# Mamba and expert layers: moving the first four-tap projection, and splitting the wait for the weights

**Trace summary.** The page is one execution under the profiler, slowest core; times in us unless marked ns, Lnnn a source line. Parts: engine busy times, 40 slices in busy tenths (PEclk is TensorE's granted clock), DMA queues, the critical chain, the costliest instruction groups (busy, mean ns, idle before and its releaser), DMA issues. The chain is left out here.

```text
span 2616.3 us, 41617 instructions
## 1 busy us (share of the span) xinstructions
PE 2155.8 (82%) x12906; PEld 1596.8 (61%) x12906; DVE 1882.6 (72%) x2557; ACT 1946.2 (74%) x3638; POOL 1971.9 (75%) x1394
## 2 busy tenths in 40 slices
PE   3777667988889888889888888888888898788994
PEld 1555545666666666567666566666665666667763
DVE  2999987778777787787877787777777778775211
ACT  4888766887787878888778878778778877776342
POOL 2999889777978778886878768787788868795312
PEclk8889787998999989989899889999889988999897
DMA  4444435656566656566556655665566665665662
GB/s 144 154 156 167 133 131 198 199 190 187 186 208 204 186 190 193 183 209 190 183 188 205 186 186 176 211 205 180 188 202 192 198 189 176 200 199 175 199 199 70
DMA packets 325644, 478.42 MB, mean 183 GB/s; under 512 B 32024, under 2 KB 207408, under 8 KB 325424
## 3 DMA queue, kind: packets, MB, share of 16 engines
q1 hardware_dynamic: 317232, 458.97, 55.2%
q0 software_dynamic: 8192, 16.79, 2.0%
HBM read 445.82 MB, written 29.83 MB: 182 GB/s over the span
## 5 line engine op out<-in xcount | busy, mean ns | idle before, releaser
L1085 POOL TENSOR_TENSOR state<-state,rows_bc 128x1024 f32<-128x1024 f32 x512 | 1204.6, 2359 | 171.2 <-DVE last L1265 148.8
L654 PE MATMUL y_acc<-ident,state 128*128 128x128 f32 x4096 | 589.9, 291 | 187.5 <-POOL state L1085 187.4
L654 PEld LDWEIGHTS y_acc<-ident,state 128*128 128x128 f32 x4096 | 499.8, 151 | 240.0 <-POOL state L1085 219.0
L1257 DVE TENSOR_TENSOR_SCAN state<-decay,last,drive 128x512 f32<-128x512 f32 x400 | 501.0, 1274 | 103.1 <-ACT decay L841 39.9
L1257 DVE TENSOR_TENSOR_SCAN state<-decay,drive 128x512 f32<-128x512 f32 x400 | 477.3, 1215 | 72.1 <-ACT decay L841 55.8
L1074 POOL TENSOR_TENSOR drive<-dtu,rows_bc 128x512 f32<-128x512 f32 x288 | 367.6, 1277 | 95.5 <-DMA rows_bc<-bc_rows 92.6
L793 PE MATMUL scratch<-xsT,w 128*128 128x128 f32 x2704 | 413.4, 299 | 0.0
L793 PEld LDWEIGHTS scratch<-xsT,w 128*128 128x128 f32 x2704 | 347.0, 201 | 92.7 <-issue 92.7
L829 ACT ACTIVATE decay<-dt,a_neg 128x512 f32<-128x512 f32 x512 | 361.9, 713 | 18.0 <-POOL dt L1092 17.4
L1234 DVE TENSOR_TENSOR drive<-dtu,rows_bc 128x512 f32<-128x512 f32 x512 | 349.2, 682 | 4.4 <-DMA rows_bc<-bc_rows 1.4
L1279 DVE TENSOR_TENSOR hg<-scratch,g_act 128x512 f32<-128x512 f32 x184 | 125.6, 683 | 242.0 <-PE scratch L793 226.3
(11 more groups left out here) (153 smaller groups left out, 2992.7 us busy)
## 6 DMA issues: line engine op xcount, KB each, us to landing
rows_bc<-bc_rows SPq DMA_DIRECT2D x512, 512.0 KB, 4.3
w<-in_W SPq DMA_DIRECT2D x522, 256.0 KB
xs<-x_sorted SPq DMA_DIRECT2D x184, 64.0 KB, 3.9
y_sorted<-ys SPq DMA_DIRECT2D x88, 128.0 KB, 3.7
rows_bc<-in_W SPq DMA_DIRECT2D x30, 256.0 KB
xn<-in_x SPq DMA_DIRECT2D x8, 512.0 KB, 6.8
res<-in_x SPq DMA_DIRECT2D x8, 512.0 KB, 6.3
out<-x SPq DMA_DIRECT2D x8, 512.0 KB, 5.2
```

The source lines that it names most:

```text
L654: mm = pe.matmul(y_acc[:, i, h * P:(h + 1) * P], state[:, k % 4, h, i * P:(i + 1) * P], ident[:], start=False, stop=(n == N - 1), is_trans ...
L1085: pool.tensor_tensor(state[:, k % 4], state[:, k % 4], rows_bc[:, row(q, k), 1:2, :].to_broadcast([P, NH, CH]), ALU.mult).then_inc(product ...
L1257: dve.tensor_tensor_scan(state[:, k % 4, h, :], decay, drive, last[:, n, h:h + 1] if s % NC else 0.0, ALU.mult, ALU.add).then_inc(scan_rea ...
```

**Starting point.**

| of the profiled execution (2617.99 us, span 2616.3 us) | |
|---|---|
| TensorE busy | 2155.8 us, 82% |
| VectorE busy | 1882.6 us, 72% |
| ScalarE busy | 1946.2 us, 74% |
| GpSimd busy | 1971.9 us, 75% |
| mean granted clock of TensorE | 0.899 |
| product with C (L1085), 512 times | 2359 ns each |
| `in_u` matmuls (L684), 512 times | 254.6 us busy, 644 ns each |
| emptying of `u` (L946), 64 times | 672 ns at the median |
| x load, issue to landing | 6.8 us at the median |
| end of issue of the forward direction's weights | 9.02 us |
| tap products (L1403), from 16.18 us | 3.84 us for both directions |
| first statistics (L1225), first projection (L684) | 19.94 us, 31.95 us |

**Reference program.**

```python
xn = layernorm(x) * gamma + beta
def mamba(x):                        # once on xn, once on xn reversed in time
    u, z = split(x @ in_w.T)         # 256 + 256 features
    u = silu(causal_conv(u, conv_w, 4 taps) + conv_b)
    dt_low, Bm, Cm = split(u @ xproj_w.T)      # 8, 16, 16
    dt = softplus(dt_low @ dt_w.T + dt_b)
    h[t] = exp(dt * A) * h[t-1] + dt * Bm * u   # 16 states per feature
    y = (h * Cm).sum(states) + u * D
    return (y * silu(z)) @ out_w.T
x1 = layernorm(x + x + forward + backward)
# experts: top 2 of 8, y = (silu(x1 @ W1 + b1) * (x1 @ W0 + b0)) @ W2 + b2
out = layernorm(x1 + sum of the two, weighted)
```

**Patch.** The first half of `u` moves from local step 0 to local step 14 of the segment before that, and so is emptied in step 15. The second half stays in step 1. The waits that guard `uc` at its emptying change with that: the first half waits for the copy of `uc` into `dtu0` (`uc0_ready`), the second for the product on GpSimd (`dtu_ready`). At the start, `mamba_loads` keeps four loads; the weights of each direction get a semaphore of their own. The tap products on VectorE come after the first statistics, and the exponentials of `a_log` on ScalarE just ahead of the first emptying of `u`. `prio` joins the loads of the experts.

```diff
--- before.py
+++ after.py
@@ -47,9 +47,10 @@
 
 
 FINISH = {2: ("turn", 0), 3: ("turn", 1), 5: ("out", 0)}
-PREPARE = {0: ("u", 0), 1: ("u", 1), 3: ("z", 0), 4: ("z", 1), 8: ("xdbl", 0), 10: ("dt", 0), 11: ("dt", 1)}
+PREPARE = {0: ("u", 1), 3: ("z", 0), 4: ("z", 1), 8: ("xdbl", 0), 10: ("dt", 0), 11: ("dt", 1)}
 GATE, SESSION, ROWS_OUT, SOFT, SUM, SKIP, ODD = 1, 6, 10, 12, 13, 13, 14
 B_TURN, DTU_TURN = 9, 15
+EARLY_U = 14
 NEXT_TURN = {29: 0, 30: 1, 45: 2, 46: 3}
 ROUTE = {12: ("best", 0), 13: ("comb", 0)}
 ROUTE_TILES = {10: [("x1T", 0), ("x1T", 1)], 11: [("logits", 0)], 13: [("rank", 0)]}
@@ -130,6 +131,8 @@
     if local in PREPARE:
         name, i = PREPARE[local]
         tiles.append((name, (seg + 1) // NSEG, (seg + 1) % NSEG, i))
+    if local == EARLY_U:
+        tiles.append(("u", (seg + 2) // NSEG, (seg + 2) % NSEG, 0))
     if local == B_TURN:
         tiles.append(("bT", *following_of(seg), 0))
     if local == DTU_TURN:
@@ -238,6 +241,7 @@
         elif e[0] == "spread":
             NORM_NO[b, e[2]] = len(NORM_NO)
 TILE_AT = {(e[0], b + e[1], e[2]): n for (b, e), n in TILE_NO.items() if e[0] in ("fold", "g", "h")}
+TILE_AT.update({("u", b + e[1], *e[2:]): n for (b, e), n in TILE_NO.items() if e[0] == "u"})
 TILE_AT.update({("mix", b + e[1], e[3]): n for (b, e), n in TILE_NO.items() if e[0] == "mix"})
 
 
@@ -432,6 +436,7 @@
 
 
         mamba_loaded, ffn_loaded = sem("mamba_loaded"), sem("ffn_loaded")
+        way_loaded = [sem(f"way_loaded_{i}") for i in range(2)]
         x_loaded, res_loaded, rows_ready, stored = (sem(n) for n in ("x_loaded", "res_loaded", "rows_ready", "stored"))
         a_ready, one_ready, pad_ready = sem("a_ready"), sem("one_ready"), sem("pad_ready")
         stats_ready, var_ready, log_ready, root_ready = sem("stats_ready"), sem("var_ready"), sem("log_ready"), sem("root_ready")
@@ -495,11 +500,12 @@
             return state[:, i].rearrange("p h t -> p (h t)").rearrange("p (e t) -> p e t", t=TAPS)
 
         mamba_loads = [
-            (ident[:], a["ident"]), (flip[:], a["flip"]), (prio[:], a["prio"]),
+            (ident[:], a["ident"]), (flip[:], a["flip"]),
             (gamma[:], a["gamma"].rearrange("(p o) -> p o", o=1)), (beta[:], a["beta"].rearrange("(p o) -> p o", o=1)),
         ]
+        way_loads = []
         for i, d in enumerate(DIRS):
-            mamba_loads += [
+            way_loads += [[
                 (in_z[:, i, :], a[d + "in_w"][:, DI:2 * DI]),
                 (state[:, 2 + i, 0, 0:DI], a[d + "in_w"][:, 0:DI]),
                 (taps(i), a[d + "conv_w"].rearrange("(o e) t -> o e t", o=1).to_broadcast([P, DI, TAPS])),
@@ -511,9 +517,9 @@
                 (out_w[:, i], a[d + "out_w"].rearrange("(h p) d -> p h d", p=P)),
                 (xproj[:, i, :, BC:XR], a[d + "xproj_w"][:, 0:R].rearrange("(h p) r -> p h r", p=P)),
                 (xproj[:, i, :, 0:BC], a[d + "xproj_w"][:, R:R + BC].rearrange("(h p) r -> p h r", p=P)),
-            ]
+            ]]
         ffn_loads = [
-            (wg[:], a["Wg"]), (bg[:], a["bg"].rearrange("(o e) -> o e", o=1).to_broadcast([P, E])),
+            (prio[:], a["prio"]), (wg[:], a["Wg"]), (bg[:], a["bg"].rearrange("(o e) -> o e", o=1).to_broadcast([P, E])),
         ]
         raw_loads = [
             (b1[:], a["b1"].rearrange("p e j -> p (e j)")), (b0[:], a["b0"].rearrange("p e j -> p (e j)")),
@@ -546,6 +552,9 @@
             sp.dma_start(xn[:], x_rows[0]).then_inc(x_loaded, 16)
             for dst, src in mamba_loads:
                 sp.dma_start(dst, src).then_inc(mamba_loaded, 16)
+            for i in range(2):
+                for dst, src in way_loads[i]:
+                    sp.dma_start(dst, src).then_inc(way_loaded[i], 16)
             sp.dma_start(res[:], x_rows[0]).then_inc(res_loaded, 16)
             for dst, src in ffn_loads:
                 sp.dma_start(dst, src).then_inc(ffn_loaded, 16)
@@ -679,6 +688,9 @@
                         mm = pe.transpose(bank[:, j * P:(j + 1) * P], xn[:, (BLK - 1 - r) if d else r, :],
                                           (flip if d else ident)[:])
                 elif name == "u":
+                    if q == 0 and c == 0 and i == 0:
+                        pe.wait_ge(way_loaded[d], 16 * len(way_loads[d]))
+                        pe.wait_ge(taps_ready, d + 1)
                     claim()
                     for t in range(TAPS):
                         mm = pe.matmul(bank, in_u[:, d, t, i * P:(i + 1) * P],
@@ -811,7 +823,6 @@
                         scratch_tile(b, off, name, *arg)
 
             pe.wait_ge(mamba_loaded, 16 * len(mamba_loads))
-            pe.wait_ge(taps_ready, 2)
             pe.wait_ge(pad_ready, 1)
             iterations(iteration)
 
@@ -904,7 +915,7 @@
                     left_wait(act, b, ("z", off, s, i))
                 act.activation(gate[:, s % 2], gate[:, s % 2], ACT.Silu)
                 for i in range(2):
-                    left_wait(act, b, ("u", off, s, i))
+                    bank_wait(act, TILE_AT["u", b + off, s, i])
                 act.activation(uc[:], uc[:], ACT.Silu).then_inc(uc_ready, 1)
 
             def even_u(q, s):
@@ -930,19 +941,29 @@
                 act.wait_ge(exp_ready, q * NSEG + s + 1)
                 act.activation(dt[:, s % 2], dt[:, s % 2], ACT.Ln, bias=1.0).then_inc(soft_ready, 1)
 
+            def rates():
+
+                for i in range(2):
+                    act.wait_ge(way_loaded[i], 16 * len(way_loads[i]))
+                act.activation(a_exp[:], a_log[:], ACT.Exp).then_inc(a_ready, 1)
+                act.wait_ge(a_ready, 1)
+                act.activation(a_neg[:], a_exp[:], ACT.Copy, scale=-1.0).then_inc(a_ready, 1)
+                act.wait_ge(a_ready, 2)
+
             def evacuate(b, q, tile):
                 name, off, s, i = tile
                 d, c = divmod(s, NC)
                 nth = TILE_NO[b, tile]
                 bank, left = scratch[:, nth % BANKS, :], scratch_free[nth % BANKS]
+                if (name, q, s, i) == ("u", 0, 0, 0):
+                    rates()
                 tile_wait(act, b, tile)
                 if name == "xnT":
                     t0 = TAPS - 1 + (i % NC) * CH
                     act.activation(xnT[:, i // NC, t0:t0 + CH], bank, ACT.Identity,
                                    bias=beta[:], scale=gamma[:]).then_inc(left, 1)
                 elif name == "u":
-                    wait(act, dtu0_ready, q * NSEG + s)
-                    wait(act, dtu_ready, q * NSEG + s)
+                    wait(act, *((dtu_ready if i else uc0_ready), q * NSEG + s))
                     act.activation(uc[:, i, :], bank, ACT.Identity, bias=conv_b[:, d, i:i + 1]).then_inc(left, 1)
                 elif name == "z":
                     act.activation(gate[:, s % 2, 2 * i:2 * i + 2, :], bank.rearrange("p (i e) -> p i e", i=2),
@@ -1052,10 +1073,6 @@
 
             act.wait_ge(mamba_loaded, 16 * len(mamba_loads))
             exp_ln_tables()
-            act.activation(a_exp[:], a_log[:], ACT.Exp).then_inc(a_ready, 1)
-            act.wait_ge(a_ready, 1)
-            act.activation(a_neg[:], a_exp[:], ACT.Copy, scale=-1.0).then_inc(a_ready, 1)
-            act.wait_ge(a_ready, 2)
             iterations(iteration)
 
         @block.gpsimd
@@ -1210,6 +1227,13 @@
             def spread_over(v):
                 return v[:].rearrange("p (i o) -> p i o", o=1).to_broadcast([P, BLK, E])
 
+            def tap_weights():
+
+                for i in range(2):
+                    dve.wait_ge(way_loaded[i], 16 * len(way_loads[i]))
+                    dve.tensor_tensor(in_u[:, i], taps(i).rearrange("p e t -> p t e"),
+                                      state[:, 2 + i, 0:1, 0:DI].to_broadcast([P, TAPS, DI]), ALU.mult).then_inc(taps_ready, 1)
+
             def stats_of(b, q, which):
 
                 if which == 0:
@@ -1224,6 +1248,8 @@
                 for i in range(BLK):
                     ins = dve.bn_stats(stats[g][:, first + i, :], src[:, i, :])
                 ins.then_inc(stats_ready, 1)
+                if which == 0 and q == 0:
+                    tap_weights()
 
             def drive_step(q, k):
 
@@ -1398,10 +1424,6 @@
                     bias_parts()
 
             dve.memset(xnT[:, :, 0:TAPS - 1], 0.0).then_inc(pad_ready, 1)
-            dve.wait_ge(mamba_loaded, 16 * len(mamba_loads))
-            for i in range(2):
-                dve.tensor_tensor(in_u[:, i], taps(i).rearrange("p e t -> p t e"),
-                                  state[:, 2 + i, 0:1, 0:DI].to_broadcast([P, TAPS, DI]), ALU.mult).then_inc(taps_ready, 1)
             iterations(iteration)
```

**Forecast.** Hand-overs between engines, no full engine, set the pace; 2616.8 - 12 (start) - 43 (boundaries) = 2562 us, shaded to 2566 us for other waits, with 8 chances in 10 between 2532 and 2602 us.

**Outcome.** Change in run time: -2.6%.

Measured in turns with the kernel before: 2547.11 us (median of 4 runs, 2542.03 to 2554.28) against 2616.49 us (2612.01 to 2617.35). The ratio is 0.974, with a 95% interval of 0.9712 to 0.9769; the medians are 69.4 us apart. The profiled execution took 2544.19 us.

What follows compares the result with a forecast made beforehand.

Steps and rivals of the forecast that it cites:

- The start: Program start: first-batch statistics can begin near 7.7 instead of 19.94, 12 us sooner, and 12 us pass to the end.
- The boundaries: 31 segment boundaries: 2.4 us off and about 1.0 us on at each, 1.4 us net, 43 us together.
- ScalarE's wait for the first half: Segment start: ScalarE waits for the step 0 projection before its next decay; 75.4 us in 31 waits, 2.4 us each.
- VectorE's wait for the last sum before the gate: Segment start: step 15's sum stands behind the projection on TensorE; 83.2 us in 30 waits, overlapping ScalarE's, counted once.
- The price of the new place: Step 14 and after: 0.67 us evacuation on ScalarE and part of a wait, about 1.0 us per boundary.
- hardly a gap: At the new place ScalarE has almost no idle time, while TensorE is idle 2.65 us ahead of a transpose.
- the other side: Step 15: ScalarE waits for the projection ahead of the decay, costing 1.8 us per boundary, 55 us; 2660 us; slower: 0.03.

**Why the prediction was right, and where its steps were wrong.**

**The main cause.** The measured 69.4 us (2616.49 to 2547.11 us) come mostly from the move of the two halves of the four-tap projection: with the move alone, and the start as before, the kernel takes 2564.4 us, 53.7 us less. TensorE takes its matmuls in the order of the program (a drive ready at 1330.15 us was transposed 12.25 us later, behind other tiles), and two halves of 3.6 us and more stood in steps 0 and 1 ahead of tiles that VectorE and ScalarE wait for: the last sum before the gate, the transposed drive of step 3, an expert tile. Now one stands there. In step 14 a half costs next to nothing: from the starts of the even scans, steps 0 to 4 of a segment take 22.49 us instead of 24.21 us with the move alone, while steps 13 to 15 take 14.79 us instead of 14.66 us. 1.76 us per segment in all, times 32, is 56 us. From the same scans, TensorE was idle for 4.0 us of steps 14 and 15 before, and for 2.5 us with the move alone. The early start, alone, gives 20.4 us.

**Direction, size and range: right.** 2566 us was forecast, with 2532 to 2602 us, and 2547.11 us was measured. A gain of 51 us was foreseen and 69.4 us came, so the sum was short by 18 us.

**The start: right at the first scan, in part by luck.** The forecast was 12 us, from statistics that need not wait for the weights. The first scan starts at 47.88 us instead of 59.82 us, 11.9 us sooner. Two errors cancelled in it. The load of x was there for the statistics at 5.04 us, where the forecast took 7.7 us, so that the first transposes are 14.95 us sooner (13.92 instead of 28.87 us). But 3 us of that were lost further on. Behind the two halves of the projection the lead was 13.85 us (24.98 instead of 38.83 us): the first half took 4.76 us, where both had taken 7.04 us before, and the last four transposes stood between the halves. Most of the rest went with the small matmuls of `dt`, which ended 11.64 us sooner (39.10 instead of 50.74 us): in the stretch from 34 to 40 us the granted clock was 0.50, the lower level of 1.2 GHz, where the kernel before had 0.92 for the same matmuls (48 to 52 us).

```profile
core 0: us, PE busy (x) PEld busy (x) DVE busy (x) ACT busy (x) POOL busy (x), PEclk, DMA share, GB/s
...
20.00:26.00 6.00, 6.00 (x20) 3.21 (x20) 0.00 (x0) 2.04 (x3) 0.00 (x0) 1.00 0.99 277
...
34.00:40.00 6.00, 5.32 (x10) 1.73 (x10) 1.23 (x7) 2.94 (x6) 1.32 (x7) 0.50 0.07 23
```

```profile
48.00:52.00 4.00, 2.06 (x8) 0.74 (x8) 0.00 (x0) 2.90 (x6) 0.00 (x0) 0.92 0.05 16
```

These rows, the first two of the kernel after and the last of the kernel before, hold a stretch, its length, the busy time of each engine and, behind POOL, the granted clock. The start itself varies too: in the traces of the kernels that keep the old start the first scan begins between 59.59 and 63.30 us, in the two with the new one at 47.88 and 48.04 us. In whole runs the start alone was worth 20.4 us (ratio 0.993, 0.9912 to 0.9948), 14 to 23 us by the interval. On top of the move it was worth 17.3 us, with the first scans 15.4 us apart. What beyond the 11.8 us at its first scan is due to the start and what to the spread of its runs (2591 to 2609 us) is open.

**The boundaries: the sum was near, the wait that it took off was the wrong one.** This is the step that failed. The forecast took off ScalarE's wait for the first half, 75.4 us in 31 places, 2.4 us each, and put 1.0 us back for the new place, which made 43 us; 60 us came in the steady part of the profile (1.87 us per segment). But ScalarE's wait was not removed: it is 97.0 us after, and 104.0 us with only the first half moved to step 14. What pays is VectorE's waiting, and for which tile depends on where the other half stands. With the second half left in step 1, as the forecast had it, VectorE's wait for the last sum before the gate fell from 83.2 to 32.2 us and the kernel gained 40.3 us; the forecast had named this wait beside ScalarE's and counted the two once. With the second half in step 0 too, as in the change, that half stands ahead of the last sum and the gate's wait is back (75.7 us), and VectorE's wait for the transposes of the turned drive of step 3, at which the forecast did not look, fell from 80.3 to 14.9 us.

Neither wait is the whole price. With both halves in step 1, behind the last sum, the gate's wait was halved to 42.0 us and the kernel took 2673.1 us, 55 us more than before, as the wait for the transposed drive rose to 196.2 us. With the second half moved behind those transposes, to step 2, this wait fell to 28.3 us, and the kernel took 2631.0 us, since VectorE waited for the next tile in the queue instead.

That 40.3 us, measured for the part that the forecast priced, lie so near to its 43 us is luck: both terms were too large. In that kernel steps 0 to 4 of a segment are 1.0 us shorter, not 2.4 us, and steps 13 to 15 are 0.01 us longer, not 1.0 us. Steps 5 to 12 are 0.5 us shorter, but 0.4 us of this shows as well with the halves in their old places and the early start alone.

**A part of the change was missed.** The forecast, and the description ahead of it, let the second half stay in step 1. The diff moves it to step 0, into the place of the first. With the first half moved to step 14 and the second left in step 1, the kernel took 2578.2 us, 40.3 us less than before; with the second in step 0 as well it took 2564.4 us. So the missed move is worth 13.9 us by the medians of four runs each, and 8.6 us between the two profiled executions; it is a large part of the 18 us by which the sum was short. TensorE's waits for GpSimd's products ahead of its sums are 169.1 us with the second half in step 1 and 122.0 us with it in step 0. That a part of the half fills these waits fits with it, but was not shown apart.

**The price of the new place was set too high.** 1.0 us per boundary was put on for emptying and a part of a wait in step 15. ScalarE does wait there (2.58 us in the boundary of the profile), and its idle time in steps 14 and 15 grew, from 2.6 to 3.6 us per segment by the even scans. Yet from step 13 to the end of step 15 a segment grew by only 0.12 us: VectorE's idle time in steps 14 and 15 is 1.3 us before and 1.4 us after, so VectorE waited hardly longer there. The forecast's "hardly a gap" for ScalarE was off as well, with these 2.6 us. For the same reason the slower time that the forecast named as the other side, 2660 us, with ScalarE held up in step 15, did not come. A time near it comes for a place without such slack: with the first half in step 5 the kernel took 2656.3 us.

**The clock has a part that was not taken apart.** At the boundary of the profile the first half ran in 5.21 us before and 3.70 us after, and the granted clock over 10 us around it was 0.66 before; TensorE had stood idle for 2.60 us ahead of the sum before it. On average over the program, though, the first half takes 4.64 us after and 4.37 us before (from the start of its first matmul to the end of its last), and the second 3.81 and 3.60 us, so the halves themselves do not run faster in their new places. The lower clock level held for 3.67 us of steps 0 to 4 of a segment before and for 1.72 us with the move alone (mean granted clock 0.899 and 0.915). The shortening does not need this: with the first half in step 5 and the second in step 0, steps 0 to 4 were 1.47 us shorter than before, with 4.61 us of them at the lower level. How much the clock gives beside it no run took apart.

**What to carry to other kernels.**

Where engines hand work to each other in steps, ask for each stretch whether the engine with the movable work is waited for there. The block of eight matmuls, 3.6 us and more, cost 1.0 to 1.7 us in the first steps of a segment, about a tenth of a microsecond two steps sooner and 2.7 us five steps later. A wait in the profile names the tile that was wanted last, not the work that delayed it: count what stands in the in-order queue ahead of that tile. Moving the block behind one awaited tile can pass the wait on to the next. And read a diff for all that moves, the piece that fills the vacated place too.

**What the runs showed of the hardware that was not expected.**

The load of x (512 KB), issued first, was waited for until 5.04 us, 4.2 us after its issue at 0.87 us, where the median of the eight x loads of that trace is 7.7 us. A path made shorter does not keep its parts: the last three matmuls of `dt` at the start took 2.76 us after (36.34 to 39.10 us) and 1.45 us before (49.29 to 50.74 us), at a granted clock of 0.50 in the stretch from 34 to 40 us and of 0.92 in that from 48 to 52 us. In both kernels TensorE had waited 4.06 us for ScalarE ahead of the matmuls of `x_dbl`; the clock was back for `dt` in the kernel before and not in the one after; why is open. On TensorE the Trainium skill, "TensorE: Matmul & The Clock Gate", section "What's actually happening", says that the throttled clock is the default state and that activity releases it; the trace agrees, with 1.00 in the stretch of steady matmuls from 20 to 26 us and 0.50 in the stretch from 34 to 40 us, behind that wait. TensorE was busy for 5.32 of these 6 us all the same.
